# First batch's front on six PSUM banks, with waking matmuls, and intermediates kept in PSUM

## The diff under test

Thirteen matmuls on a blank tile are put at the head of TensorE's list. The first batch's front gets a bank for nearly every stage, out of the banks that are unused until the scans begin. The tanh of the convolution goes to the convolution's bank, the log of softplus to a PSUM bank (for later batches, half of it), and the attention scores stay in the bank they are made in. C is projected together with B (32 columns) and turned afterwards, where it had its own 24 matmuls. The one-hot rows of the chosen experts are made from the turned index by a comparison with a rank column, where one-hot tiles were turned. The mask set-up is cut in four pieces and put later. All the tables of ages are new.

```diff
+    head = {"turn": (f_ps,), "x": (r_ps, ffn_ps[0]), "z": (f_ps, ffn_ps[1]), "conv": (ffn_ps[1], h_t[0]),
+            "xproj": (h_t[1],), "cturn": (h_t[0],), "dt": (r_ps, ffn_ps[0])}
+    def front_bank(b, stage, i=0):
+        if b == 0:
+            return head[stage][i]
+        return r_ps if stage == "z" else f_ps
+    def log1p(b, i):
+        return pair(front_bank(b, "dt", i)) if b == 0 or i else dt_abs[:, 0:2, :]
...
+    def wake():
+        pe.wait_ge(s["blank_set"], 1)
+        for _ in range(WAKE):                                  # 13
+            mm(h_t[1][:, :], blank[:, 0:P], blank[:, :], start=True, stop=True)
...
     def f_xproj(b, j):
-        n, m = 0, NS if j else P
+        n, m = 0, 2 * NS if j else P
-    def f_cproj(b):
-                    last = mm(f_ps[:, a * NS:a * NS + NS], u_t[b % 2][:, k, a * P:a * P + P],
-                              part[:, k, 2 * P:2 * P + NS], start=(n == 0), stop=(n == 3 * CT - 1))
+    def f_cturn(b):
+        for a in range(TT):
+            last = turn(bank[:, a * 2 * NS:(a + 1) * 2 * NS], bc_t[:, a * P:a * P + P],
+                        ident[0:2 * NS, 0:2 * NS])
     def f_dtproj(b, i):
-        take(f_ps, ("f_pos", 2 * b + i + 1))
+        bank = front_bank(b, "dt", i)
+        take(bank, ("f_dt" if b == 0 or i else "f_pos", 2 * b + i + 1))
...
     def f_ztanh(b, i):
-        act.wait_ge(s["f_silu"], 2 * b + 2)
-        go(th[:, 2 * i:2 * i + 2, :], pair(r_ps), ACT.Tanh, scale=0.5)
+        act.wait_ge(s["f_quant"], 2 * b + i + 1)
+        go(th[:, 2 * i:2 * i + 2, :], pair(front_bank(b, "z", i)), ACT.Tanh, scale=0.5)
     def f_vtanh(b, i):
-        if b:
-            act.wait_ge(s["f_z"], 2 * b)
-        go(th[:, 2 * i:2 * i + 2, :], v[:, 2 * i:2 * i + 2, :], ACT.Tanh, scale=QS)
+        go(pair(front_bank(b, "conv", i)), v[:, 2 * i:2 * i + 2, :], ACT.Tanh, scale=QS)
     def f_softplus(b):
-            go(o, o, ACT.Ln, bias=1.0)
+            go(log1p(b, i), dt_abs[:, 2 * i:2 * i + 2, :], ACT.Ln, bias=1.0)
...
     def a_gate(u):
-            last = stt(out=sc[:, a, :], in0=x1[:, a, :], scalar=a_mv[:, a, 0:1], in1=pair(r_ps, a),
+            last = stt(out=pair(r_ps, a), in0=x1[:, a, :], scalar=a_mv[:, a, 0:1], in1=pair(r_ps, a),
...
     def g_turn_hot(u):
-                last = turn(hb[:, i, a * P:a * P + P], hot[:, i, a, :], identb[:, :])
+                last = turn(pair(f_ps, i)[:, a * P:a * P + P],
+                            topf[:, a, i:i + 1].to_broadcast([P, P]), ident[:, :])
+    def g_hcopy(u):                                            # was a copy on ScalarE
+        ts(hot_t[:, :, cols], pair(f_ps)[:, :, cols], rank_col[:, 0:1], None, ALU.is_equal)
...
 AT_F0 = {
-    "pe.f_proj_x": (480, 481), "pe.f_turn": (480,), "pe.f_conv": (482, 482), "pe.f_proj_z": (480, 483),
-    "pe.f_xproj": (483, 483), "pe.f_cproj": (483,), "pe.f_dtproj": (483, 483), "act.f_norm": (480,),
-    "act.f_xn_copy": (481,), "act.f_xcopy": (482, 483), "act.f_q": (482, 483), "act.f_tap": (482, 482, 483, 483),
...
+    "pe.f_proj_x": (480, 480), "pe.f_turn": (480,), "pe.f_conv": (481, 481), "pe.f_proj_z": (480, 481),
+    "pe.f_xproj": (482, 482), "pe.f_cturn": (484,), "pe.f_dtproj": (483, 484), "act.f_norm": (480,),
+    "act.f_xn_copy": (480,), "act.f_xcopy": (481, 483), "act.f_q": (481, 484), "act.f_tap": (482, 482, 485, 485),
...
 AT = {
-    "dve.setup_masks": (2,), "pe.hadamard_out": (1,), "act.hadamard_out": (2,),
+    "dve.setup_masks": (5, 5, 5, 5), "pe.hadamard_out": (2,), "act.hadamard_out": (8,),
```

More of the change, by code:

```diff
@@ new lines @@
+    "act.f_abs": (704, 720), "pool.f_rstd": (420,), "act.f_tap": (464, 464, 520, 520), "pe.f_proj_x": (444, 460),
+    "act.f_xn_copy": (440,), "dve.f_gate": (652, 696), "pe.f_cturn": (748,), "pe.f_conv": (516, 557),
+    "act.f_u": (584, 624), "dve.f_stats": (408,), "act.f_q": (464, 520), "sp.x_load": (480,),
+    "dve.f_silu": (548, 600), "sp.b_store": (696,), "pe.f_dtproj": (636, 724), "act.f_ztanh": (641, 680),
+    "dve.f_clip": (456, 512), "dve.f_dt": (736, 740), "pe.f_xproj": (628, 628), "act.f_norm": (416,),
@@ new lines @@
+    "act.f_exp": (680, 697), "act.f_softplus": (712,), "dve.f_uclip": (577, 596), "pool.f_rstd": (484,),
+    "pe.f_turn": (500,), "act.f_abs": (672, 696), "act.f_xn_copy": (512,), "pe.f_proj_z": (588, 660),
+    "act.f_norm": (504,), "act.f_vtanh": (560, 592), "sp.b_store": (628,), "pe.f_dtproj": (636, 684),
+    "act.f_ztanh": (600, 664), "sp.x_load": (568,), "act.f_xcopy": (528, 537), "dve.f_dtu": (724, 728),
+    "pe.f_xproj": (604, 628), "act.f_q": (529, 538), "pe.f_cturn": (724,), "act.f_split": (632,),
@@ new lines @@
+    "dve.p_mask": (657,), "pe.ffn_down": (660, 668, 676, 676), "dve.a_mask": (368,), "pe.o_turn": (302, 316),
+    "act.a_probs": (376,), "pe.a_scores": (348,), "pool.a_rstd": (364,), "pool.p_sum": (668,),
+    "pool.hot_diff": (468,), "pool.n_rstd": (388,), "dve.g_weights": (456,), "dve.g_hcopy": (460,),
+    "pe.ffn_base": (404, 428, 494, 500, 548, 564), "pe.g_lora": (452,),
+    "pe.ffn_lora": (469, 476, 493, 493, 494, 501, 509, 516, 548, 564, 565, 581), "pool.o_gate": (332, 332),
+    "act.ffn_act": (473, 473, 482, 496, 505, 513, 528, 529, 561, 576, 584, 592), "pe.o_proj": (332,),
@@ new lines @@
+    "pe.ffn_lora": (428, 444, 444, 460, 461, 476, 476, 484, 492, 492, 508, 524), "pe.ffn_ranks": (548, 549, 551),
+    "pe.ffn_down": (552, 553, 554, 554), "pe.ffn_down_lora": (554,), "act.a_probs": (360,), "act.n_copy": (376,),
+    "act.g_exp": (392,), "act.g_ecopy": (424,),
+    "act.ffn_act": (440, 448, 456, 464, 472, 488, 488, 488, 497, 497, 498, 498), "pool.o_gate": (308, 312),
+    "pool.a_rstd": (340,), "pool.ffn_pair": (452, 461, 461, 468, 468, 476, 492, 492, 493, 493, 493, 493),
+    "pool.p_sum": (494,), "dve.o_skip": (304, 312), "dve.o_x1": (336,), "dve.g_top": (388,), "dve.g_select": (420,),
@@ new lines @@
+    "act.f_q": (512, 528), "act.f_tap": (521, 521, 537, 537), "act.f_vtanh": (536, 560), "act.f_u": (552, 572),
+    "act.f_ztanh": (520, 536), "act.f_split": (592,), "act.f_ccopy": (608,), "act.f_abs": (600, 624),
+    "act.f_exp": (600, 624), "act.f_softplus": (632,), "pool.f_rstd": (225,), "dve.f_stats": (226,),
+    "dve.f_clip": (230, 520), "dve.f_conv": (529, 552), "dve.f_silu": (544, 560), "dve.f_uclip": (545, 568),
+    "dve.f_gate": (528, 544), "dve.f_dt": (644, 644), "dve.f_dtu": (644, 644),
@@ new lines @@
+    "pe.g_turn_e": (500,), "pe.ffn_base": (460, 468, 524, 532, 604, 604),
+    "pe.ffn_lora": (500, 500, 508, 516, 532, 540, 556, 572, 604, 604, 620, 620), "pe.ffn_ranks": (621, 621, 644),
+    "pe.ffn_down": (636, 645, 652, 676), "pe.ffn_down_lora": (676,), "act.a_qk": (225,), "act.n_norm": (409,),
+    "act.a_probs": (400,), "act.n_copy": (456,), "act.g_exp": (488,), "dve.g_hcopy": (492,), "act.g_ecopy": (496,),
+    "act.ffn_act": (504, 504, 512, 520, 544, 560, 600, 600, 616, 616, 617, 626), "pool.o_gate": (316, 324),
@@ L198 @@
+    "dve.p_mask": (645,), "dve.e_out": (688,),
 }
@@ L238, in build @@
         WX = 2 * P + NS
-        w_x3 = [sb(f"w_x3_{i}", [P, CT, WX], BF16) for i in range(3)]
+        w_x3 = [sb(f"w_x3_{i}", [P, CT, P + 2 * NS], BF16) for i in range(3)]
         w_dt = sb("w_dt", [P, DI])
@@ L302, in build @@
         g_w = sb("g_w", [P, 2, TT])
-        hot = sb("hot", [P, 2, TT, P], BF16)
+        rank_col = sb("rank_col", [P, 1])
+        blank = sb("blank", [P, 512], BF16)
+        two = sb("two", [P, 1])
         hot_t = sb("hot_t", [P, 2, T])
@@ L546, in f_turn @@
                 pe.wait_ge(s["f_xn"], b + 1)
-                take(f_ps, ("f_xn_t", b + 1))
+                bank = front_bank(b, "turn")
+                take(bank, ("f_xn_t", b + 1))
                 for k in range(DK):
                     for a in range(TT):
-                        last = turn(pair(f_ps, k)[:, a * P:a * P + P], x_t[:, a, k * P:k * P + P], ident[:, :])
+                        last = turn(pair(bank, k)[:, a * P:a * P + P], x_t[:, a, k * P:k * P + P], ident[:, :])
                 last.then_inc(s["f_turned"], 1)
@@ L564, in f_proj_x @@
             def f_proj_x(b, i):
-                take(f_ps, ("f_clip", 2 * b + i + 1))
-                project(f_ps, b, i).then_inc(s["f_projx"], 1)
+                bank = front_bank(b, "x", i)
+                take(bank, ("f_clip", 2 * b + i + 1))
+                project(bank, b, i).then_inc(s["f_projx"], 1)
             def f_conv(b, i):
@@ L571, in f_conv @@
                 pe.wait_ge(s["f_quant"], 2 * b + i + 1)
-                take(f_ps, ("f_conv", 2 * b + i + 1))
+                bank = front_bank(b, "conv", i)
+                take(bank, ("f_silu", 2 * b + i + 1))
                 for j in range(2):
@@ L576, in f_conv @@
                         for part in range(3):
-                            last = mm(pair(f_ps, j), conv_d[:, c, part, tap, :], q[:, c, tap:tap + T],
+                            last = mm(pair(bank, j), conv_d[:, c, part, tap, :], q[:, c, tap:tap + T],
```

(142 more changed lines are left out.)

204 lines of the change are left out of this document (85 added, 119 removed).

## What the kernel has to compute

```python
def mixer(x):                                  # x = layernorm(input)
    x, z = split(x @ W_in.T)                   # 512 + 512 channels
    x = clip(round(x / .05), -128, 127) * .05
    u = silu(causal_conv4(x) + conv_b)
    u = clip(round(u / .05), -128, 127) * .05
    dt_in, B, C = split(u @ W_x.T, [128, 16, 16])
    dt = softplus(dt_in @ W_dt.T + dt_bias)
    for t in range(256):                       # 512 channels x 16 states
        h = exp(dt[t] * A) * h + dt[t] * u[t] * B[t]
        y[t] = (h * C[t]).sum(states)
    return fwht((y + D * u) * silu(z)) @ W_out.T

x = x + mixer(layernorm(x))
scores = (ctx @ Wq.T + bq) @ (ctx @ Wk.T + bk).T / 8 * layernorm(x)
x = x + softmax(where(mask, -inf, scores))
xf = layernorm(x)
w, i = top_k(xf @ gate_w.T, 2); w = softmax(w)
out = 0
for e in range(8):
    h1 = xf @ w1.T + 2 * xf @ A1[e].T @ B1[e].T
    h3 = xf @ w3.T + 2 * xf @ A3[e].T @ B3[e].T
    act = silu(h1) * h3
    out += w_full[:, e] * (act @ w2.T + 2 * act @ A2[e].T @ B2[e].T)
return x + out
```

## Where the time went without the edit

| | before |
|---|---|
| time, median of 3 (lowest to highest) | 435.57 us (433.95 to 436.37) |
| the profiled execution: time, span | 433.68 us, 431.9 us |
| busy in the span: PE, DVE, ACT, POOL | 344.1, 357.5, 254.9, 285.2 us |
| mean granted TensorE clock | 0.905 |
| scans (VectorE), each | 128, 1211 ns |
| last scan starts | 359.9 us |

### One profiled run, no edit

How to read it: one execution, slowest core, us unless ns; L and a number is a source line. 1 busy time by engine, 2 the same in 40 slices (tenths; PEclk the granted TensorE clock), 3 DMA queues, 4 the chain that set the end, 5 groups by cost and what they waited for, 6 DMA issues and landing times. The chain is left out here.

```text
span 431.9 us, 6830 instructions
## 1 busy us (share of the span) xinstructions
PE 344.1 (80%) x1924; PEld 271.4 (63%) x1924; DVE 357.5 (83%) x593; ACT 254.9 (59%) x647; POOL 285.2 (66%) x360
## 2 busy tenths in 40 slices
PE   1857566595785975789989998696979899999987
PEld 0644344373564754568777667475757788787885
DVE  7830299999999999899999999999999997665421
ACT  2461897558795557947865685387574873214231
POOL 1800097477568286629999674489999999626654
PEclk9996588589597795699999999799999999999999
DMA  7920101020200210000000210100100000000000
GB/s 274 367 90 12 64 31 44 24 73 4 74 26 0 68 57 26 24 26 24 27 26 2 74 26 25 49 26 26 50 26 14 13 25 2 0 22 3 3 12 14
DMA packets 12501, 19.14 MB, mean 44 GB/s; under 512 B 1072, under 2 KB 8688, under 8 KB 12208
## 3 DMA queue, kind: packets, MB, share of 16 engines
q1 hardware_dynamic: 12464, 18.71, 13.2%
HBM read 17.59 MB, written 1.11 MB: 43 GB/s over the span
## 5 line engine op out<-in xcount | busy, mean ns | idle before, releaser
L1179 POOL TENSOR_TENSOR bu<-b_rep,dtu 128x512 f32<-128x512 f32 x128 | 164.5, 1294 | 92.6 <-DVE h L1424 44.5
L984 ACT ACTIVATE decay<-dt,small 128x255 f32<-128x255 f32 (+1 forms) x320 | 122.8, 424 | 67.1 <-DVE h L1424 66.7
L1424 DVE TENSOR_TENSOR_SCAN h<-decay,bu 128x512 f32<-128x512 f32 x128 | 154.7, 1211 | 1.8 <-ACT decay L984 0.8
L629 PE MATMUL h_t<-small,h 128*128 128x128 f32 x512 | 85.1, 299 | 35.1 <-DVE acc L1435 34.0
L629 PEld LDWEIGHTS h_t<-small,h 128*128 128x128 f32 x512 | 64.4, 153 | 56.3 <-DVE h L1424 27.8
L1435 DVE SCALAR_TENSOR_TENSOR acc<-h_t,c_t,acc 128x512 f32<-128x512 f32 x120 | 87.5, 729 | 0.2
L738 PE MATMUL work<-xf_t,ffn 128*128 128x256 f32 (+1 forms) x240 | 50.1, 354 | 2.4 <-DVE x L1586 1.5
L738 PEld LDWEIGHTS work<-xf_t,ffn 128*128 128x128 f32 x240 | 39.9, 199 | 8.0 <-issue 4.0
L1213 POOL TENSOR_TENSOR aw<-hg,h 128x256 f32<-128x256 f32 (+1 forms) x60 | 37.3, 625 | 10.0 <-DVE hg L1568 7.7
L560 PE MATMUL work<-xn_t,w_in 128*128 128x256 f32 x128 | 36.0, 435 | 9.8 <-ACT xn_t L880 3.3
L1067 ACT ACTIVATE ht<-work 128x256 f32<-128x256 f32 (+1 forms) x60 | 20.1, 334 | 37.1 <-PE work L752 36.9
(11 more groups left out here) (140 smaller groups left out, 505.6 us busy)
## 6 DMA issues: line engine op xcount, KB each, us to landing
b_rep<-b_rows SPq DMA_DIRECT2D x32, 256.0 KB, 3.4
ffn<-in_ffn SPq DMA_DIRECT2D x1, 3912.0 KB, 15.3
x_t<-in_x SPq DMA_DIRECT2D x4, 256.0 KB, 3.4
w_in<-in_w_in SPq DMA_DIRECT2D x1, 1024.0 KB, 6.6
x_res<-in_x SPq DMA_DIRECT2D x4, 256.0 KB, 3.3
out<-x SPq DMA_DIRECT2D x3, 256.0 KB, 2.1
h<-in_w_x SPq DMA_DIRECT2D x1, 544.0 KB, 7.4
aw<-in_w_out SPq DMA_DIRECT2D x1, 512.0 KB, 8.4
```

Of the source, the lines that this page charges most:

```text
L629: last = turn(h_t[k % 2][:, c * P:c * P + P], h[:, (4 * g + c) % HRING, m * P:m * P + P], ident[:, :])
L984: last = go(bank[:, j, 1:], dt[b % 2][:, c, cols][:, 1:], ACT.Exp, scale=a_log[:, c, n + j:n + j + 1])
L1179: made = tt(into, blocks_of(b_rep[:, g % BRING, :], blocks), dtu[b % 2][:, c:c + 1, cols].to_broadcast([P, blocks, cols.stop - cols.start] ...
L1424: ve.tensor_tensor_scan(h[:, k % HRING, :], decay[k % 2][:, :], bu[:, k % 3, :], 0.0, ALU.mult, ALU.add).then_inc(s["scanned"], 1)
```

## Forecast, written ahead of the run

The prediction took the first batch's front, then VectorE from its first scan at 54.84 us, as the limit. Front savings of 10.5 + 1.5 + 3 - 1 = 14 us took 435.6 to 421.5 us; it predicted 421 us, 413 to 428 us.

## On the chip

| | before | after |
|---|---|---|
| time, median (lowest to highest) | 434.78 us (433.95 to 436.37), 4 runs | 417.20 us (414.93 to 417.65), 4 runs |
| the profiled execution: time, span | 433.68 us, 431.9 us | 416.82 us, 415.0 us |
| busy in the span: PE, DVE, ACT, POOL | 344.1, 357.5, 254.9, 285.2 us | 344.2, 348.9, 253.0, 281.9 us |
| first scan starts | 54.8 us | 39.5 us |
| last scan starts | 359.9 us | 349.0 us |

A forecast was written before the change was run, and what follows sets the result against it.

The forecast's parts named there:

- The front's terms: First batch's front, before the first scan: 10.5 + 1.5 + 3 - 1 = 14 us were to be gained.
- The loss of 1 us: Front: Hadamard matmuls between the two projections and the next batch's norm on ScalarE were to cost about 1 us.
- The first term: Front up to the B/dt projection: with u whole at about 24.5 us, that projection was to start about 10.5 us earlier.
- The dt bank gives another 3 us.: Second dt projection in the front: no longer waiting for ScalarE to read the shared bank was to save 3 us.
- What the projection's 1.93 us hang on: B/dt projection of u in the front: its 4.81 us might fall by 1 to 2 us if the woken clock stays up.
- The end merely shifts.: Scans and TensorE-bound end: all wait for the first scan's start, so what the front gives back is the gain.
- Later, one-hots, scores and log cost VectorE about what they did.: Stages after the front: VectorE's cost was to stay about the same, with nothing counted for the moved order.
- The range: Whole kernel: 421 us predicted, 413 to 428 us; faster 0.91, within 0.5% 0.05, slower 0.04.
- the main mechanism: First batch's front: VectorE's scans wait for it, so shortening it was to give the gain, 14 us in sum.
- The strongest rival: Scans, 55 to 330 us: moved places leave VectorE idle 6% (16.5 us), time about 438 us; chance of slower 0.04.

## Looking back

### Why the prediction was right

Main cause: the first batch's front, during which no scan can run, became 15.3 us shorter (first scan at 54.8 us before, 39.5 us after). With the new front alone put into the old kernel, the time fell from 434.05 to 421.70 us, 12.4 of the 17.6 us. With the old front put back into the changed kernel and everything else new, it took 436.94 us against 434.24 us: without the new front nothing is gained. The other 4 to 5 us come from the new later stages, and only together with the new front: with the old front put back the end after the last scan was as short as in the changed kernel, but the scans took 8.0 us longer than in the kernel before, since the next batch's pieces now stood among the first of them.

- *The front's terms.* The forecast said 10.5 us until the projection of u starts (the 24 matmuls that make dt's input and B, and after the change C), 1.5 us in that projection, 3 us from the separate banks of the two dt projections behind it, minus 1 us for the Hadamard matmuls moved between them: 14 us. Measured: the projection starts 10.85 us earlier (34.86 to 24.01 us), it takes 1.93 us less (4.81 to 2.88 us), and from the first dt projection to the end of the second exponential it is 2.24 us less (41.72 to 49.09 us before, 28.66 to 33.79 us after). The loss of 1 us did not come: between the two kinds of projection it was 0.28 us less, since the Hadamard matmuls stand where C's own matmuls had stood. The sum is 15.3 us. The first term came out because it was a chain of rows, each with the wait that a bank or a place in the list had caused.
- *"The dt bank gives another 3 us."* This term was sized wrong: in its own stretch a bank each is worth 0.9 us. With one bank again, in the changed kernel with the front put back and in the one with the single bank, the same stretch took 6.1 and 6.0 us, against 5.1 us with a bank each. The other 1.3 us of the 2.24 us are TensorE's clock: the two dt projections took 1.44 and 2.05 us before, at a granted clock of 0.71 and 0.50, and with the front put back, in one bank too, 1.10 us each.
- *What the projection's 1.93 us hang on.* I had made it depend on the waking. That was wrong: without the 13 waking matmuls the projection took 2.88 us as well, and the kernel 417.42 us; with the old front put back, and no waking, it took 2.89 us; with 43 waking matmuls in place of 13 it took 4.50 us. The granted clock over it was 0.58 before (0.50, the lower level of 1.2 GHz, for the first half), 1.00 after and without waking, and 0.62 with 43. So this term is a matter of which level of the clock the projection meets, and no part of the change is shown to secure the higher one. With the 1.3 us above, 3.2 of the front's 15.3 us are such luck; without them the front would have given about 12.1 us (an estimate, the difference of the two).
- *"The end merely shifts."* The forecast took the scans and the end as they were, so that every microsecond of the front would be one of the end. Both changed: from the first scan to the last it took 4.4 us more, since VectorE idled 14.2 us there in place of 6.4 us, and from the last scan to the end 6.0 us less. The idling came with the new later stages and not with the early start: with the new front alone in the old kernel VectorE idled 7.4 us, and a first scan 12.8 us earlier gave 12.4 us. Whether the last microseconds of the front still pass to the end in the changed kernel is not shown. Held back by 30 more waking matmuls, so that the first scan came 5.1 us later, it lost 1.8 us by the medians and 3.6 us by the ratios to the kernel before, but it also met a granted clock of 1.00 where the changed kernel had 0.50 and 0.75, and VectorE's waits behind those matmuls were 2.85 us shorter.
- *"Later, one-hots, scores and log cost VectorE about what they did."* This step failed. VectorE's busy time fell by 8.6 us (357.5 to 348.9 us), of which the list by form shows SiLU at 963 to 670 ns and the attention's last step at 762 to 481 ns, eight of each. And the stage after the last scan, where TensorE is busy nine tenths, went from 72.0 us (also with the new front alone) to 66.0 us (also with the old front put back), with 6.5 us less of TensorE's work in it. The matmuls missing there, 16 of the experts' base products and 8 of the output projection among them, are not fewer in the whole program: they stand ahead of the last scan now, and their places are set by the new tables. Whether VectorE's cheaper work was needed to fit them in among the scans no run separates.
- *The range.* The span's 16.9 us are the front's 15.3 us, minus 4.4 us by which the scans took longer from first to last, plus the 6.0 us of the shorter end. So 417.2 us lies 4 us under the forecast 421 us and inside 413 to 428 us. The main mechanism was forecast rightly; that the total came so close is in part luck, since the terms that were missed have opposite signs. The strongest rival, a VectorE left idle by the moved places, was real in kind: it idled 7.8 us more than before, about half of the 16.5 us that the rival needed, and 3.4 us less work took back part of it.

Within the front, in the changed kernel, the old order costs 14.0 us (431.22 us) and the single bank 5.3 us (422.51 us); both together with no waking cost 19.7 us, so they add up within the 2 us to which such differences are known. These are prices in a kernel whose later tables were made for the new front, and the front alone was worth 12.4 us in the old one.

### What to carry to other kernels

Look for banks and buffers that a steady stage needs and that are free while its first input is made, as six banks were here: give each step of that start its own, and put set-up work in the list behind what the start waits for, since here the order was worth more than twice the banks. Before the gain of a stage is put down to a bank or an order, compare TensorE's granted clock over the same matmuls: here 3.2 of the front's 15.3 us were the clock. The same holds for a delay that is meant to price a start: here the clock of later stages differed too, and so its price stayed open. When a re-tuned schedule is carried by one part, put that part alone into the old kernel as well as taking it out of the new one; here the two answers were 12.4 and 19.7 us.

### What the runs showed of the hardware

A VectorE operation with two float32 inputs in SBUF varied in time where GpSimd was at work, and the same operation with one input in PSUM did not. The instructions of the SiLU's line, first of the kernel before, then of the kernel after (columns: shortest, median and longest in ns, first and last start in us):

```profile
L1392 DVE SCALAR_TENSOR_TENSOR v<-dt_abs,v x8: 659/700/1428, 26.5 to 226.5; 128x512 f32<-128x512 f32 x8
```

```profile
L1429 DVE SCALAR_TENSOR_TENSOR v<-work,v x7: 657/665/691, 18.9 to 210.7; 128x512 f32<-128x512 f32 x7
L1429 DVE SCALAR_TENSOR_TENSOR v<-h_t,v x1: 691/691/691, 22.0 to 22.0; 128x512 f32<-128x512 f32 x1
```

Before, the one at 138.4 us took 1.43 us beside a GpSimd multiply from 138.05 to 139.32 us, and the one at 143.0 us, which began with GpSimd idle, 0.66 us; after, the one at 210.7 us took 0.68 us beside GpSimd multiplies from 210.38 to 212.88 us. The attention's last step likewise went from 471/484/1507 ns to 474/484/484 ns. The Trainium skill, page "SBUF — State Buffer", section "Who interferes with whom", says that a VectorE instruction with two SBUF inputs contends with a GpSimd instruction that reads SBUF, and that one with at most one, outside its two-port modes, does not. The traces agree in both directions; no run here took GpSimd away to prove it.

Waking TensorE at the head did not decide its clock 15 us later. With 43 matmuls on the blank tile the granted clock was 0.57 from 28 to 32 us, after 2.06 us of work in the 4 us ahead; in the kernel with the new front alone and no waking it was 1.00 from 28 to 32 us, after 2.03 us of work. The Trainium skill, page "TensorE: Matmul & The Clock Gate", section "What's actually happening", says that the throttled clock is the default and activity releases it. The turn at 7.5 us agrees (0.63 us with waking, 1.09 us without); what set the level at 28 us in these two kernels the runs do not show.
